# Four chained graph layers with layer norm: the first two products of the first group's first two graphs as float32 matmuls, one load from ScalarE's queue, and a new order of the first stretch

## The chip, the cores and the metric

The kernel runs on one core of a Trainium2 chip. The metric is the device time of one execution, in microseconds; the median of three runs is given. The engines are named as in the profile: PE (TensorE), DVE (VectorE), ACT (ScalarE), POOL (GpSimd) and SP (SyncE, which here issues nearly all loads and stores). They run their own instruction streams in order and meet at semaphores.

## The reference

There are 32 graphs of 256 nodes with 256 features; every graph has its own dense 256 x 256 adjacency matrix. Four graph layers follow each other, each as x = layernorm(x + layer(x)):

```
L0:  h = x W0 + b0;  y = (adj h) / rowsum(adj)
L1:  y = relu((adj x) W1) * mask(x has a nonzero)
L2:  A' = adj + I;  d = rsqrt(rowsum(A'));  y = relu((d A' d) x W2 + b2)
L3:  transition T from adj * exp(leaky_relu(s_j + s_i + ab)), rows normalised
     y = relu(x Wk0 + (T x) Wk1 + (T T x) Wk2 + bk)
```

The attention logits s of L3 come from x Wv and the two halves of aw; the kernel folds Wv, aw, bv and ab into two short vectors first. All is float32.

## The kernel before, in words

Graphs are worked on in groups of four (SLOTS = 4); `g` is the place of a graph in its group, `k` the number of the group. A graph's tiles are 128 x 512: two halves of 256 columns. The products of a graph have names. s1 is x W0, s2 is adj h, s3 is adj x1, s4 the product with W1, s5 the product of adj + I (scaled), s6 the one with W2, s7 a transposition, s8 to s11 belong to L3. Nearly every product is made of float32r matmuls in three parts: each operand is split into a high part (a copy, rounded to float32r) and a low part (the operand less its high part), and low x high, high x low and high x high are summed. With two halves of the rows and two of the contraction this is 12 matmuls of 256 columns (lines 264 to 280; `mm` on lines 268 to 270 and 278). ACT makes the high parts (`copy`, line 570), DVE or POOL the low parts. So s1 waits for both parts of xT and W0, s2 for both parts of h and of adj, s3 for both parts of x1 (`x1_hi`, `x1_lo`) and so on.

For the layer norm of L0 DVE reads the row sums of s2 from PSUM (`sums0`, line 1225), adds x with its bias (`first_x_bias`, 1324; `first_y0`, 1316), takes statistics (1213) and their scale (`variance_eps`, 1217); POOL takes the power (`first_power`, 941) and normalises (`norm0`, 958). The result X1 is what s3 multiplies.

The order of all instructions on every engine is written out by hand, with one list per engine for the first stretch (`first_iteration`: PE line 408, ACT 673, POOL 988, DVE 1353), one for the loop body and one for the last groups. The lists of the loop and of the end are the same before and after. In the first stretch the group 0 goes through s1 to s5, group 1 through s1; the loop begins with s6 of group 0. Ahead of it PE warms up with 20 transpositions of the identity (line 394). Within the first stretch PE also makes the attention vectors (`attention_vectors`, line 396: 12 float32 matmuls of 2 columns), for which ACT's queue issues four loads (`load_attention_vectors`, line 668: wvT, aw, bv and, as a broadcast to all partitions, ab). DVE takes the vectors up in `attention_constants` (1329) and splits the later weights in `weights_lo` (1342).

SP issues the loads of group 0 graph by graph: xT, adj, then the x of the graph before. Then come w1, the xT of group 1 (each after s1 has freed its tile), the later weights, and the broadcasts b2 and bk. ACT's queue issues W0 and the broadcast b0.

## Time and profile before

| | us |
|---|---|
| median of three runs | 554.5 |
| lowest, highest | 554.24, 556.11 |
| span of the profiled execution (its own time) | 554.9 |
| PE busy in it | 535.5 |

The span goes from the first to the last instruction of one profiled execution; no other time of that execution is given. Engine names with a q (ACTq, SPq) are an engine's queue of DMA issues. A line number is that of the instruction in the kernel; helpers such as `copy` or `mm` give one line to many steps, so that the tiles named beside it (out<-in) tell the step. PE's matmuls are pipelined: the distance between starts, not the length of one, tells what a matmul costs.

### The profile page before, as it was taken

How to read it: one execution, taken by the hardware profiler on the slowest of the kernel's cores; microseconds unless marked ns; L12 is line 12 of the kernel's file. 1: busy time of each engine (PE TensorE's matmuls, PEld its weight loads, DVE VectorE, ACT ScalarE, POOL GpSimd, SP SyncE). 2: the span in 40 equal slices, each digit the busy share in tenths (PEclk: the TensorE clock that was granted, in tenths of full speed). 3: DMA queues.
4: the chain of work that ended last, by engine and by line, in shares of the span. 5: the costliest groups of instructions: out<-in, count | busy, mean ns of one | idle time of the engine just before them, and what ended most of it. 6: DMA issues, size and time to landing. Idle time of an engine off the chain costs nothing.

```text
span 554.9 us, 12273 instructions
## 1 busy us (share of the span) xinstructions
PE 535.5 (96%) x4064; PEld 512.1 (92%) x4064; DVE 501.1 (90%) x1223; ACT 416.3 (75%) x927; POOL 459.2 (83%) x574
## 2 busy tenths in 40 slices
PE   7799999999999999999999999999999999999984
PEld 6699999999999999999999999999999998999873
DVE  4978989989999889999899899998999988799887
ACT  5468787697876879768885978868797687965665
POOL 4869998989988899888989899898998889582454
PEclk9989999999999999999999999999999999999998
DMA  8733011340132401323104311235004210100003
GB/s 289 237 130 111 23 40 41 133 158 12 38 111 78 151 19 38 113 95 113 38 19 151 120 50 38 72 98 170 19 19 132 76 58 2 58 20 2 0 1 151
DMA packets 25222, 44.73 MB, mean 81 GB/s; under 512 B 3184, under 2 KB 3824, under 8 KB 25200
## 3 DMA queue, kind: packets, MB, share of 16 engines
q1 hardware_dynamic: 24336, 43.79, 24.2%
q10 hardware_dynamic: 864, 0.66, 0.4%
q8 instruction: 12, 0.20, 0.1%
q14 instruction: 10, 0.08, 0.0%
HBM read 36.05 MB, written 8.39 MB: 80 GB/s over the span
## 4 chain that ended last, share of the span: by engine, by line
PE 83%; DVE 10%; DMA 2%; issue 2%; POOL 1%; ACT 1%; ACTq 0%; SPq 0%; POOLq 0%; DVEq 0%
PE pair L278 36%; PE ring L268 12%; PE ring L270 12%; PE ring L269 12%; PE pair L270 2%; PE pair L268 2%; PE pair L269 2%; PE ring L347 2%; DVE stats L1215 2%; DMA ab_bc<-ab_dram 1%; PE ring L371 1%; DVE ring L1297 1%; DMA xT_in<-xT_dram 1%; DVE nod_lo L1255 1%; DVE X L1303 1%
## 5 line engine op out<-in xcount | busy, mean ns | idle before, releaser
L653 ACT ACTIVATE X<-X,nmr,rstd 128x256 f32<-128x256 f32 x190 | 102.4, 592 | 47.0 <-POOL nmr L956 46.6
L939 POOL TENSOR_TENSOR rstd<-powin,minus_half 128x2 f32<-128x2 f32 (+1 forms) x124 | 103.5, 838 | 33.6 <-DVE nmean L1223 33.6
L1215 DVE BATCH_NORM_STATS2 stats<-X 128x6 f32<-128x512 f32 x128 | 89.7, 706 | 1.2
L268 PE MATMUL ring<-adj_hi,nod_lo 128*128 128x256 f32 x256 | 74.0, 289 | 2.6 <-DVE nod_lo L1250 1.7
L570 ACT ACTIVATE fea_hi<-ring 128x512 fp32r<-128x512 f32 x96 | 56.8, 593 | 24.1 <-PE ring L270 18.3
L270 PE MATMUL ring<-adj_hi,nod_hi 128*128 128x256 f32 x256 | 73.0, 285 | 0.0
L269 PE MATMUL ring<-adj_lo,nod_hi 128*128 128x256 f32 x256 | 72.9, 285 | 0.0
L268 PE MATMUL ring<-W_hi,fea_lo 128*128 128x256 f32 x256 | 72.3, 282 | 0.0
L270 PE MATMUL ring<-W_hi,fea_hi 128*128 128x256 f32 x256 | 71.7, 280 | 0.0
L269 PE MATMUL ring<-W_lo,fea_hi 128*128 128x256 f32 x256 | 71.4, 279 | 0.0
L1207 DVE TENSOR_TENSOR fea_lo<-ring,fea_hi 128x512 fp32r<-128x512 f32 x96 | 63.8, 682 | 8.1 <-ACT fea_hi L570 7.8
L969 POOL TENSOR_TENSOR tmp<-tmp,adj_in 128x512 f32<-128x512 f32 x32 | 46.6, 1467 | 19.5 <-ACT tmp L636 19.5
L268 PEld LDWEIGHTS ring<-adj_hi,nod_lo 128*128 128x128 f32 x256 | 49.5, 193 | 3.5 <-DVE nod_lo L1250 1.9
L269 PEld LDWEIGHTS ring<-adj_lo,nod_hi 128*128 128x128 f32 x256 | 49.6, 194 | 0.3
L270 PEld LDWEIGHTS ring<-adj_hi,nod_hi 128*128 128x128 f32 x256 | 49.6, 194 | 0.0
L268 PEld LDWEIGHTS ring<-W_hi,fea_lo 128*128 128x128 f32 x256 | 48.2, 188 | 0.2 <-DVE fea_lo L1207 0.2
L269 PEld LDWEIGHTS ring<-W_lo,fea_hi 128*128 128x128 f32 x256 | 48.1, 188 | 0.0
L270 PEld LDWEIGHTS ring<-W_hi,fea_hi 128*128 128x128 f32 x256 | 48.1, 188 | 0.0
L927 POOL TENSOR_TENSOR adj_lo<-adj_in,adj_hi 128x512 fp32r<-128x512 f32 x32 | 40.9, 1300 | 8.3 <-ACT adj_hi L570 8.3
L977 POOL TENSOR_TENSOR h_lo<-P,h_hi 128x512 fp32r<-128x512 f32 x32 | 39.3, 1230 | 9.9 <-ACT h_hi L570 9.9
L962 POOL TENSOR_SCALAR X<-X,nmean,rstd 128x256 f32<-128x256 f32 x64 | 42.3, 670 | 0.7 <-POOL rstd L943 0.5
L278 PE MATMUL pair<-WB_hi,fea_lo 128*128 128x512 f32 x128 | 41.7, 407 | 0.0
(124 smaller groups left out, 1907.5 us busy)
## 6 DMA issues: line engine op xcount, KB each, us to landing
adj_in<-adjT_dram SPq DMA_DIRECT2D x64, 256.0 KB, 2.8
xT_in<-xT_dram SPq DMA_DIRECT2D x32, 256.0 KB, 3.6
X<-x_dram SPq DMA_DIRECT2D x32, 256.0 KB, 2.6
out_dram<-X SPq DMA_DIRECT2D x32, 256.0 KB, 2.0
P<-wk_dram SPq DMA_DIRECT2D x3, 256.0 KB, 5.0
P<-w_dram SPq DMA_DIRECT2D x2, 256.0 KB, 5.7
X<-bk_dram SPq DMA_DIRECT2D x3, 128.0 KB, 5.3
P<-w_dram ACTq DMA_DIRECT2D x1, 256.0 KB, 3.9
```

Source lines behind the costliest of these rows:

```text
L268: mm(o, lhs(1, t, i), rhs(0, t), start=t == 0, stop=False)
L269: mm(o, lhs(0, t, i), rhs(1, t), start=False, stop=False)
L270: last = mm(o, lhs(0, t, i), rhs(0, t), start=False, stop=t == 1)
L278: last = mm(o, lhs(left, t, i), rhs(right, t), start=t == 0 and left == 1, stop=t == 1 and left == right)
L570: return nc.scalar.activation(dst, src, ACT.Copy)
L653: half = nc.scalar.activation(nodes(target)[:, t, :], nodes(source)[:, t, :], ACT.Identity, scale=rstd[l][g][:, t:t + 1], bias=nmr[l][g][: ...
L927: tt(adj_lo[g][:, :], adj_in[g][:, :], adj_hi[g][:, :], ALU.subtract).then_inc(adj_ready, 1)
L939: tt(rstd[l][g][:, 0:n], powin[l][g][:, 0:n], minus_half[:, 0:n], ALU.pow).then_inc(rstd_ready[l], 1)
L962: last = ts(nodes(X1[g])[:, t, :], nodes(X0[g])[:, t, :], nmean[0][g][:, t:t + 1], rstd[0][g][:, t:t + 1], ALU.add, ALU.mult)
L969: tt(tmp[g][:, :], tmp[g][:, :], adj3_in[g][:, :], ALU.mult).then_inc(al_ready, 1)
L1207: tt(fea_lo[g][:, :], ring[g][:, :], fea_hi[g][:, :], ALU.subtract).then_inc(ready, 1)
L1215: nc.vector.bn_stats(stats[l][g][:, :], by_turns(x3(g, last) if l == 3 else X[l][g])).then_inc(st_ready[l], 1)
```

## The change

EARLY = 2: the first two graphs of the first group go another way through s1 and s2. `early_s1` multiplies xT_in and W0 as they were loaded, as float32, in 4 matmuls instead of 12; `early_h` copies the result from PSUM to the tile X2 (made 4 columns wider, with ones in the columns that give the row sums); `early_s2` multiplies adj_in and that tile, again in 4 float32 matmuls. For these two graphs no low or high part of xT, and none of h, is made. The split of adj stays (s3 needs it), and `diag_sum`, which adds the identity to adj_in in place, waits for `early_s2` there. The split of W0 moves from ahead of the first stretch into it (`w0_hi`, `w0_lo`). The load of xT of graph 1 goes to ACT's queue, behind W0 and ahead of b0. SP's first loads are reordered, and so are the four lists of the first stretch. In the diff below, the counts of semaphores that change with the two graphs left out, and declarations, are cut.

```diff
@@ -230,12 +235,17 @@
         for g in range(SLOTS):
             store(g, k, left == 0)
 
-    for g in range(SLOTS):
-        for load in (load_xT, load_adj):
-            load(g, 0, before=False)
-        if g >= 1:
-            load_x(g - 1, 0, before=False)
-    load_x(SLOTS - 1, 0, before=False)
+    load_xT(0, 0, before=False)
+    load_adj(0, 0, before=False)
+    load_adj(1, 0, before=False)
+    load_xT(2, 0, before=False)
+    load_x(0, 0, before=False)
+    load_adj(2, 0, before=False)
+    load_xT(3, 0, before=False)
+    load_x(1, 0, before=False)
+    load_adj(3, 0, before=False)
+    load_x(2, 0, before=False)
+    load_x(3, 0, before=False)
     sp.dma_start(P0[1][:, 0:C], w1).then_inc(w1_loaded, 16)
     for g in range(SLOTS):
...
+    def product_of_floats(dst, lhs, rhs):
+
+        for i, o in enumerate(dst):
+            for t in range(2):
+                last = mm(o, lhs[:, t * N + i * P:t * N + (i + 1) * P], rhs[:, t, :], start=t == 0, stop=t == 1)
...
+    def early_s1(g):
+        pe.wait_ge(w0_loaded, 16)
+        pe.wait_ge(xT_loaded[g], 16)
+        bank = h_bank(g, True)
+        product_of_floats([bank[:, 0:N], bank[:, N:2 * N]], xT_in[g], W0_in).then_inc(s1_done, 1)
+
+    def early_s2(g):
+        pe.wait_ge(ones_ready, 1)
+        pe.wait_ge(adj_loaded[g], 16)
+        pe.wait_ge(first_h_ready, g + 1)
+        product_of_floats([pair[g % 2][:, i, 0:FA] for i in range(2)], adj_in[g], mixed(X2[g])).then_inc(s2_done, 1)
+
     def s1(g, kn, first=False):
         if first and kn == 0:
-            pe.wait_ge(first_xT_ready, g + 1)
+            pe.wait_ge(w0_ready, 1)
+            pe.wait_ge(first_xT_ready, g + 1 - EARLY)
...
     def first_iteration():
-        s1(0, 0, first=True)
-        s1(1, 0, first=True)
-        s2(0, 0, first=True)
-        s2(1, 0, first=True)
+        early_s1(0)
+        early_s1(1)
+        early_s2(0)
         s1(2, 0, first=True)
+        early_s2(1)
         s1(3, 0, first=True)
         s2(2, 0, first=True)
         s2(3, 0, first=True)
         s3(0, 0, first=True)
+        s3(1, 0, first=True)
         attention_vectors()
-        s3(1, 0, first=True)
         s3(2, 0, first=True)
         s4(0, 0)
         s4(1, 0)
@@ -427,8 +457,8 @@
         s4(3, 0)
         s1(2, 1, first=True)
         s1(3, 1, first=True)
+        s5(1, 0, first=True)
         s5(0, 0, first=True)
-        s5(1, 0, first=True)
         s5(2, 0, first=True)
         s5(3, 0, first=True)
...
     warm_up()
-    pe.wait_ge(w0_ready, 1)
     first_iteration()
...
+    def early_h(g):
+        act.wait_ge(s1_done, g + 1)
+        copy(mixed(X2[g])[:, :, 0:F], nodes(h_bank(g, True))).then_inc(first_h_ready, 1)
+
+    def w0_hi():
+        act.wait_ge(w0_loaded, 16)
+        copy(W0[0][:, :, :], W0_in).then_inc(w0_hi_ready, 1)
...
     def first_iteration():
-        xT_hi_part(0, 0)
+        w0_hi()
         adj_hi_part(0, 0, first=True)
-        xT_hi_part(1, 0)
+        early_h(0)
+        xT_hi_part(2, 0)
         adj_hi_part(1, 0, first=True)
-        h_hi_part(0, 0, first=True)
-        xT_hi_part(2, 0)
-        h_hi_part(1, 0, first=True)
+        early_h(1)
+        xT_hi_part(3, 0)
         adj_hi_part(2, 0, first=True)
-        xT_hi_part(3, 0)
         adj_hi_part(3, 0, first=True)
         h_hi_part(2, 0, first=True)
         h_hi_part(3, 0, first=True)
+        xT_hi_part(0, 1)
+        x1_hi(0, 0)
         load_attention_vectors()
-        xT_hi_part(0, 1)
+        from_ring(0, s3_done, 0, fea_hi, t1_hi_ready)
+        x1_hi(1, 0)
+        diag_hi(0, 0)
+        x1_sum(0, 0)
         xT_hi_part(1, 1)
+        w1_hi()
+        x1_hi(2, 0)
         xT_hi_part(2, 1)
-        w1_hi()
-        x1_hi(0, 0)
-        x1_hi(1, 0)
-        x1_hi(2, 0)
-        x1_sum(0, 0)
-        diag_hi(0, 0)
-        from_ring(0, s3_done, 0, fea_hi, t1_hi_ready)
+        from_ring(1, s3_done, 0, fea_hi, t1_hi_ready)
+        xT_hi_part(3, 1)
+        diag_hi(1, 0)
+        from_ring(2, s3_done, 0, fea_hi, t1_hi_ready)
+        x1_sum(2, 0)
+        x1_hi(3, 0)
         x1_sum(1, 0)
-        from_ring(1, s3_done, 0, fea_hi, t1_hi_ready)
-        x1_hi(3, 0)
-        from_ring(2, s3_done, 0, fea_hi, t1_hi_ready)
+        x1_sum(3, 0)
         weights_hi()
-        xT_hi_part(3, 1)
-        x1_sum(2, 0)
-        x1_sum(3, 0)
         from_ring(3, s3_done, 0, fea_hi, t1_hi_ready)
-        norm(1, 0, 0)
-        diag_hi(1, 0)
-        xd_hi(0, 0, first=True)
         diag_hi(2, 0)
         norm(1, 1, 0)
+        norm(1, 0, 0)
+        xd_hi(0, 0, first=True)
         xd_hi(1, 0, first=True)
         norm(1, 2, 0)
         xd_hi(2, 0, first=True)
...
     act.dma_start(W0_in, w0.rearrange("p (t f) -> p t f", t=2)).then_inc(w0_loaded, 16)
+    act.dma_start(xT_in[1][:, :], graph(xT, 1, 0)).then_inc(xT_loaded[1], 16)
     act.wait_ge(pool_c, 3)
     copy(absum[0][:, 0:1], minus_half[:, 0:1])
     act.dma_start(b0_bc[:, :], b0.to_broadcast([P, F])).then_inc(b0_loaded, 16)
-    act.wait_ge(w0_loaded, 16)
-    copy(W0[0][:, :, :], W0_in).then_inc(w0_hi_ready, 1)
...
-    def diag_sum(g, k):
+    def diag_sum(g, k, first=False):
         pool.wait_ge(adj_ready, count(g, k))
+        if first and g < EARLY:
+            pool.wait_ge(s2_done, g + 1)
         ident2 = ident[:, :].unsqueeze(1).to_broadcast([P, 2, P])
...
     def first_iteration():
         adj_lo_part(0, 0)
-        diag_sum(0, 0)
         adj_lo_part(1, 0)
+        diag_sum(0, 0, first=True)
         adj_lo_part(2, 0)
-        diag_sum(1, 0)
         first_power(0)
+        diag_sum(1, 0, first=True)
         adj_lo_part(3, 0)
         norm0(0, 0)
+        first_degree_power(0)
         first_power(1)
+        first_degree_power(1)
         norm0(1, 0)
-        first_degree_power(0)
-        first_degree_power(1)
         first_power(2)
         norm0(2, 0)
         xT_lo_part(0, 1)
         first_power(3)
+        diag_sum(2, 0)
         norm0(3, 0)
         xT_lo_part(1, 1)
+        first_degree_power(2)
         xT_lo_part(2, 1)
-        diag_lo(0, 0)
-        diag_sum(2, 0)
         xT_lo_part(3, 1)
         power(1, 0, 0)
+        diag_lo(0, 0)
+        masked(0, 0)
         power(1, 1, 0)
-        masked(0, 0)
+        mean_scale(1, 0, 0)
         masked(1, 0)
-        mean_scale(1, 0, 0)
         mean_scale(1, 1, 0)
         power(1, 2, 0)
-        first_degree_power(2)
+        diag_lo(1, 0)
+        masked(2, 0)
+        diag_lo(2, 0)
+        mean_scale(1, 2, 0)
         first_degree_power(3)
-        masked(2, 0)
-        diag_lo(1, 0)
-        mean_scale(1, 2, 0)
-        diag_lo(2, 0)
         power(1, 3, 0)
...
+    def w0_lo():
+        dve.wait_ge(w0_hi_ready, 1)
+        tt(W0[1][:, :, :], W0_in, W0[0][:, :, :], ALU.subtract).then_inc(w0_ready, 1)
...
     def first_iteration():
-        first_xT_lo(0)
-        first_xT_lo(1)
+        w0_lo()
+        first_xT_lo(2)
         first_x_bias(0)
-        h_lo_part(0, 0, first=True)
-        first_xT_lo(2)
-        h_lo_part(1, 0, first=True)
         sums0(0, 0)
         first_y0(0)
         statistics(0, 0, 0)
-        sums0(1, 0)
         variance_eps(0, 0, 0)
         first_xT_lo(3)
         first_x_bias(1)
+        h_lo_part(2, 0, first=True)
+        sums0(1, 0)
         first_y0(1)
-        h_lo_part(2, 0, first=True)
         statistics(0, 1, 0)
+        h_lo_part(3, 0, first=True)
+        sums0(2, 0)
         variance_eps(0, 1, 0)
         first_x_bias(2)
-        h_lo_part(3, 0, first=True)
-        sums0(2, 0)
+        x1_lo(0, 0)
         first_y0(2)
         statistics(0, 2, 0)
         variance_eps(0, 2, 0)
         first_x_bias(3)
-        x1_lo(0, 0)
+        sums0(3, 0)
         x1_lo(1, 0)
-        sums0(3, 0)
         first_y0(3)
         statistics(0, 3, 0)
         variance_eps(0, 3, 0)
@@ -1385,23 +1423,23 @@
         w1_lo()
         from_ring(0, t1_hi_ready, 0, t1_ready)
         from_ring(1, t1_hi_ready, 0, t1_ready)
+        mask_of_x1(0, 0)
+        from_ring(2, t1_hi_ready, 0, t1_ready)
         attention_constants()
+        y1(0, 0)
         x1_lo(3, 0)
-        from_ring(2, t1_hi_ready, 0, t1_ready)
-        y1(0, 0)
+        y1(1, 0)
         statistics(1, 0, 0)
-        y1(1, 0)
+        statistics(1, 1, 0)
+        mask_of_x1(1, 0)
         variance_eps(1, 0, 0)
-        statistics(1, 1, 0)
         y1(2, 0)
         variance_eps(1, 1, 0)
+        mask_of_x1(2, 0)
         statistics(1, 2, 0)
-        mask_of_x1(0, 0)
-        mask_of_x1(1, 0)
+        from_ring(3, t1_hi_ready, 0, t1_ready)
+        mask_of_x1(3, 0)
         variance_eps(1, 2, 0)
-        mask_of_x1(2, 0)
-        mask_of_x1(3, 0)
-        from_ring(3, t1_hi_ready, 0, t1_ready)
         weights_lo()
         y1(3, 0)
...
+    for g in range(EARLY):
+
+        last = nc.vector.memset(mixed(X2[g])[:, :, F:FA], 1.0)
+    last.then_inc(ones_ready, 1)
```

## Rows read from the trace of the kernel before

**Rows 1.** The page's busy times: us, share of the span, instructions of each engine.
```profile
PE 535.5 (96%) x4064; PEld 512.1 (92%) x4064; DVE 501.1 (90%) x1223; ACT 416.3 (75%) x927; POOL 459.2 (83%) x574
```

**Rows 2.** PE's waits, 46 to 500 us: who waited for whom, us, times, longest.
```profile
PE ring L268 <- DVE nod_lo L1255: 1.0, 1, 1.0
```

**Rows 3.** Chain of waits, 0 to 60 us: start, length, what.
```profile
19.24 7.74 DMA ab_bc<-ab_dram
```

**Rows 4.** PE's groups (busy us, mean ns), then the timeline (start, length), to 14 us.
```profile
L394 PE MATMUL pair<-ident 128*128 128x128 f32 x20 | 4.2, 404 | 1.5 <-POOL minus_half L1194 1.5
...
4.64 0.63 ACT L570 ACTIVATE W_hi<-P 128x512 fp32r<-128x512 f32 x1 [1.97 <-DMA P<-w_dram]
...
6.74 0.36 PE L268 MATMUL ring<-W_hi,xT_lo 128*128 128x256 f32 x1 [0.99 <-DVE xT_lo L1314]
...
8.11 0.28 PE L270 MATMUL ring<-W_hi,xT_hi 128*128 128x256 f32 x1
...
9.04 1.28 POOL L927 TENSOR_TENSOR adj_lo<-adj_in,adj_hi 128x512 fp32r<-128x512 f32 x1 [0.49 <-ACT adj_hi L570]
9.09 1.78 DVE L1327 TENSOR_TENSOR X<-X,b_bc 128x512 f32<-128x512 f32 x1
...
9.69 0.63 ACT L570 ACTIVATE xT_hi<-xT_in 128x512 fp32r<-128x512 f32 x1 [0.24 <-DMA xT_in<-xT_dram]
...
13.29 0.16 DVE L1228 TENSOR_SCALAR powin<-pair 128x2 f32<-128x2 f32 x1 [0.62 <-PE pair L278]
```

**Rows 5.** Timeline of 15 to 29 us.
```profile
15.61 1.09 POOL L943 TENSOR_TENSOR rstd<-powin,minus_half 128x2 f32<-128x2 f32 x1 [1.55 <-DVE nmean L1223]
...
17.89 0.35 ACTq L670 DMA_DIRECT2D P<-wvT_dram  x1
17.95 1.09 POOL L962 TENSOR_SCALAR X<-X,nmean,rstd 128x256 f32<-128x256 f32 x2
...
19.24 0.46 ACTq L671 DMA_DIRECT2D ab_bc<-ab_dram  x1
...
21.66 1.36 POOL L947 TENSOR_TENSOR rstd<-powin,minus_half 128x2 f32<-128x2 f32 x2
...
23.86 0.39 PE L268 MATMUL ring<-adj_hi,nod_lo 128*128 128x256 f32 x1 [1.66 <-DVE nod_lo L1250]
...
27.02 1.05 PE L402 MATMUL pair<-aw_sb,P 128*128 128x2 f32 x8 [1.48 <-DMA ab_bc<-ab_dram]
...
28.38 0.37 PE L268 MATMUL ring<-adj_hi,nod_lo 128*128 128x256 f32 x1
```

**Rows 6.** Timeline of 31 to 47 us, DVE and PE.
```profile
31.91 0.15 DVE L1332 COPY P<-pair 128x4 f32<-128x4 f32 x1
...
32.41 1.14 DVE L1250 TENSOR_TENSOR nod_lo<-X,nod_hi 128x512 fp32r<-128x512 f32 x1
33.67 0.69 DVE L1207 TENSOR_TENSOR fea_lo<-ring,fea_hi 128x512 fp32r<-128x512 f32 x1
...
36.44 1.28 DVE L1222 TENSOR_SCALAR powin<-stats 128x2 f32<-128x2 f32 x1
...
45.73 1.67 DVE L1255 SCALAR_TENSOR_TENSOR nod_lo<-X,rstd,nod_hi 128x256 fp32r<-128x256 f32 x4
...
46.66 0.39 PE L268 MATMUL ring<-adj_hi,nod_lo 128*128 128x256 f32 x1 [0.96 <-DVE nod_lo L1255]
```

**Rows 7.** Windows: stretch, us, busy by engine, mean granted PE clock, DMA, GB/s.
```profile
25.54:28.38 2.84, 1.36 (x12) 1.36 (x13) 2.73 (x6) 2.84 (x11) 2.49 (x3) 1.00 1.05 386
...
29.07:32.55 3.48, 3.48 (x19) 3.48 (x18) 1.18 (x5) 1.12 (x2) 3.48 (x5) 0.52 0.36 133
```

**Rows 8.** DMA issues: times, KB, median us to landing, 0 to 40 and 2.55 to 2.6.
```profile
b_bc<-b_dram ACTq DMA_DIRECT2D x1, 128.0 KB, 5.4
...
ab_bc<-ab_dram ACTq DMA_DIRECT2D x1, 0.5 KB, 7.7
...
X<-x_dram SPq DMA_DIRECT2D x1, 256.0 KB, 6.4
```

More of the change, by code:

```diff
@@ L29 @@
 WARM_UP = 20
+EARLY = 2
 FP = mybir.dt.float32
@@ L78, in build @@
         X1 = slots("X1_", C)
-        X2 = slots("X2_", C)
+        X2 = slots("X2_", 2 * FA)
         X3 = slots("X3_", C)
@@ L113, in build @@
         first_xb_ready, xb_ready = sem("first_xb_ready"), sem("xb_ready")
-        h_hi_ready, h_ready = sem("h_hi_ready"), sem("h_ready")
+        h_hi_ready, h_ready, first_h_ready = sem("h_hi_ready"), sem("h_ready"), sem("first_h_ready")
+        ones_ready = sem("ones_ready")
         deg_ready, z0_ready = sem("deg_ready"), sem("z0_ready")
@@ L156, in count, with split_count @@
             return SLOTS * k + g + 1
+        def split_count(g, k):
+            return count(g, k) - EARLY
         def nodes(tile):
@@ L182, in build, with graph @@
         C_LOADED = 16 * (len(c_loads) + 4)
+        def graph(dram, g, k):
+            return dram[bass.ds(k * SLOTS + g, 1)].rearrange("a p c -> (a p) c")
         block = ctx.enter_context(nc.Block())
@@ L188, in _ @@
         def _(sp):
-            def graph(dram, g, k):
-                return dram[bass.ds(k * SLOTS + g, 1)].rearrange("a p c -> (a p) c")
             def load_xT(g, kn, before=True):
@@ L271, in product @@
                 return last
+            def product_of_floats(dst, lhs, rhs):
+                for i, o in enumerate(dst):
+                    for t in range(2):
+                        last = mm(o, lhs[:, t * N + i * P:t * N + (i + 1) * P], rhs[:, t, :], start=t == 0, stop=t == 1)
+                return last
             def product_by_turns(dst, lhs, rhs):
@@ L308, in s2 @@
             def s2(g, kn, first=False):
-                pe.wait_ge(h_ready, count(g if first else min(2 * g + 1, 3), kn))
+                pe.wait_ge(h_ready, split_count(g if first else min(2 * g + 1, 3), kn))
                 pe.wait_ge(adj_ready, count(g, kn))
@@ L971, in xT_lo_part @@
             def xT_lo_part(g, kn):
-                pool.wait_ge(xT_hi_ready, count(g, kn))
+                pool.wait_ge(xT_hi_ready, split_count(g, kn))
                 tt(xT_lo[g][:, :], xT_in[g][:, :], xT_hi[g][:, :], ALU.subtract).then_inc(xT_ready, 1)
@@ L1209, in h_lo_part @@
             def h_lo_part(g, kn, first=False):
-                dve.wait_ge(h_hi_ready, count(g, kn))
+                dve.wait_ge(h_hi_ready, split_count(g, kn))
                 tt(mixed(h_lo[g])[:, :, 0:F], nodes(h_bank(g, first)), mixed(h_hi[g])[:, :, 0:F], ALU.subtract).then_inc(h_ready, 1)
@@ L1267, in y2b @@
                 dve.wait_ge(z2_ready, count(g, k))
-                stt(X2[g][:, :], ring[g][:, :], 0.0, X2[g][:, :], ALU.max, ALU.add).then_inc(y_ready[2][g], 1)
+                stt(X2[g][:, 0:C], ring[g][:, :], 0.0, X2[g][:, 0:C], ALU.max, ALU.add).then_inc(y_ready[2][g], 1)
             def p0(g, k):
@@ L1310, in norm3 @@
                 last.then_inc(x_ready[3][g], 1)
+            def w0_lo():
+                dve.wait_ge(w0_hi_ready, 1)
+                tt(W0[1][:, :, :], W0_in, W0[0][:, :, :], ALU.subtract).then_inc(w0_ready, 1)
             def first_xT_lo(g):
-                dve.wait_ge(xT_hi_ready, g + 1)
+                dve.wait_ge(xT_hi_ready, g + 1 - EARLY)
                 tt(xT_lo[g][:, :], xT_in[g][:, :], xT_hi[g][:, :], ALU.subtract).then_inc(first_xT_ready, 1)
@@ L1715, in _ @@
                 nc.vector.memset(mixed(h_lo[g])[:, :, F:FA].bitcast(FP), 0.0).then_inc(x3_free[g], 16)
-            dve.wait_ge(w0_hi_ready, 1)
-            tt(W0[1][:, :, :], W0_in, W0[0][:, :, :], ALU.subtract).then_inc(w0_ready, 1)
             first_iteration()
```

## The prediction, made before the changed kernel was run

> **What bounds the kernel now.** I read the page first: the span is 554.9 us and PE is busy for 535.5 of it [rows 1]. PE's waits come next. Between 46 and 500 us PE waits once, for 1.0 us, and that wait ends when s5(0) starts at 46.66 [rows 2, 6]. From there to 500 us the time is PE's own work, the change leaves that work alone, and so what the first stretch saves or loses until PE enters s5 is carried to the end. The chain of waits of the first 60 us gives the largest single wait in it: the load of ab, from 19.24 for 7.74 us [rows 3]. The timeline then says what each engine stands behind: s3(0) waits for x1_lo (1.66 us of idle), the attention vectors for the load of ab (1.48 us), and s5(0) for xd_lo (0.96 us) [rows 5, 6]. Last, the windows: from 29.07 to 32.55 the mean granted clock is 0.52, its lower level of 1.2 GHz [rows 7]. It fell after 2.84 us that held only idle time and the thin attention products, and half of those 3.48 us, 1.7, was lost by it.
>
> So the forecast is one difference: when does PE enter s5, against 46.66. I follow the path in five steps.
>
> **1. The f32 products.** A split product is 12 matmuls; the starts of s1(0)'s twelve lie between 6.74 and 8.11 [rows 4], and I use 1.4 us. The early ones are 4 f32 matmuls of 256 columns (258 in s2). No row has one. Below stands the f32 matmul of 2 columns in the attention vectors, 8 in 1.05 us [rows 5], 0.13 each. Above, a warm-up transpose's own mean length, 0.40 for 128 columns, as if none overlapped: 0.8 for 256 [rows 4]. The nearest row is the warm-up's rate, same type, same engine, directly ahead: 20 of 128 columns in 4.2 us, 0.21, so 0.42 for 256 and 1.7 us a product. That is 0.3 more than the split product; four make 1.2 us more PE work, in a stretch where PE has idle time.
>
> The Trainium skill (FP8 and Floating Point Precision, TensorE Precision Notes) speaks against the edit on PE: a true float32 product is four passes through the array. By it a product would be 16 passes of 0.117 (1.4 by 12), 1.9 us; the three on the early path would end 0.6 us later, still ahead of the DVE work that step 2 waits for, and the dearest end of the range (0.8) would be out.
>
> **2. Up to the first normalised tile.** Warm-up ends at 5.6 to 5.7; W0 has landed at 4.6 [rows 4]. early_s1(0) then runs 5.6 to 7.3 instead of 6.74 to 8.4; its copy (0.63, the length of ACT's copies [rows 4]) ends at 8.1. early_s1(1) fills 7.3 to 9.0, early_s2(0) runs to 10.7, s1(2) to 12.1, early_s2(1) to 13.8. The sums of s2(0) were read on DVE at 13.29 before [rows 4]. What DVE has ahead of them is first_x_bias(0). x(0) landed 6.4 us after its issue at 2.58, at 8.98 [rows 8]; xT(2), which came 0.7 later (9.69 [rows 4]), now has its place in the queue, and x(0) comes at 9.7. The split of xT(2) ends on DVE at 10.3. There the same conflict waits as before: the bias addition of 9.09 took 1.78 us beside POOL's adj_lo (9.04 for 1.28) and ended 0.55 after it [rows 4]. Alone I take 0.7, so 11.0; held by POOL's adj_lo(1) of 10.2 to 11.5 it ends at 12.0. I take it as held. The sums move from 13.29 to 12.0, and first_power(0), 2.3 us behind them (15.61 [rows 5]), to 14.3. norm0(0) ended 3.4 us after that start (17.95 + 1.09 - 15.61 [rows 5]); diag_sum(1) now lies between, with half as many elements as adj_lo's 1.28 some 0.7, so 4.1: norm0(0) ends at 18.4 instead of 19.04.
>
> The Trainium skill (SBUF - State Buffer, "SBUF: two separate sides") calls the port pair that VectorE and GpSimd share an exclusive lock. The 1.78 us fits it. By it diag_sum(0), which now stands right behind adj_lo(1) on POOL, could take the pair once more, and all behind the bias addition would come 0.7 us later.
>
> **3. s3(0) and s3(1).** x1_hi(0) now follows at once (18.45 to 19.1; before it stood behind three xT copies and w1), x1_lo(0) ends on DVE, behind first_x_bias(2), at 20.0, and s3(0) runs 20.05 to 21.45. It started at 23.86: 3.8 us gained. s3(1) is moved ahead of the attention vectors. For its tile POOL has, after norm0(0), a degree power (0.68, half of 1.36), a power of 1.09, another 0.68 and norm0(1) of 1.09 [rows 5], to 21.95; the copy, behind from_ring(0), ends at 22.85 and the subtraction at 23.5. s3(1) runs 23.6 to 25.0, with 2.15 us of idle ahead of it. It started at 28.38: here the gain is 4.8 us.
>
> **4. The attention loads.** This is where the gain is given back. The four loads were issued behind h_hi(3) at 17.89 [rows 5]; now they stand behind x1_hi(0), which waits for norm0(0). They are issued at 18.45, the load of ab 1.35 later (19.24 - 17.89) at 19.8. It took 7.7 us; the other small broadcast from ScalarE's queue, b0, took 5.4 [rows 8]. SP's loads, beside which ab came in, wait for s1(3), which ended just ahead of 17.89 and now ends at 16.3 (xT(3) is split on DVE by 14.8, then 1.4): they are further on when ab is issued. I take the middle, 6.6: landed at 26.5, ends 25.2 and 27.5. PE waits 1.5 us at the attention vectors, as before. They take 1.36 (27.02 to 28.38 [rows 5]); s3(2) ends at 29.3.
>
> **5. From there to s5.** DVE is the bound, with no gap left: s3(2), ACT's copy (0.85 with the handover), from_ring(2) on DVE at 30.2. Before, 12.06 us lay between that subtraction and xd_lo(0) (33.67 to 45.73 [rows 6]). attention_constants (31.91 to 32.41) and x1_lo(3) (0.6 unheld) move into this stretch, 1.1 together; out of it goes, wholly or not, the 1.1 us for which a two-column powin was held beside POOL (1.28 against some 0.15). I take half: 12.06 + 1.1 - 0.55 = 12.6, xd_lo(0) at 42.8 [rows 6]. PE's order has s5(1) first now, so xd_lo has to end for two graphs (4 instructions, 1.67) instead of one: s5 at 44.5. PE has nine products between s3(2) and s5, 12.6 us, and has been waiting since 41.9.
>
> The sum: 46.66 - 44.5 = 2.1 us less, with the clock left high. Span 554.9 - 2.1 = 552.8. The span stands 0.4 above the median of the three runs, 554.5, so I carry the difference over: **552.4 us**. A ceiling for any gain: the idle times named above (1.66, 1.48, 0.96) and the clock's 1.7 are 5.8 us, less 1.2 for the f32 products, 4.6.
>
> The other edits cost nothing on the path. Two memsets stand at DVE's start, where it waits for W0's copy of 4.64. The xT(1) load on ScalarE's queue takes 0.4 us of issue while ACT waits for W0 [rows 4]. diag_sum's new waits are over (10.9 and 14.0) when POOL reaches them; if not, adj_lo and first_power queue behind.
>
> **Rivals.**
> *The clock falls again* (553.7). After the change PE has 2.9 us (25.0 to 27.9) with only idle time and thin products, against the 2.84 before which it fell [rows 7]. For it: nearly the same pattern. Against: ab may land a microsecond earlier. Price: s3(2) and s4(0) at half rate, 1.7 in all, of which 1.3 lies ahead of DVE's y1; gain 0.8.
> *The loads land early* (551.1). If ab takes b0's 5.4, the attention vectors start 1.2 earlier, the idle stretch is shorter than the one before which the clock fell, and if POOL doesn't hold DVE in step 5 either, the gain is 2.1 + 1.2, 3.3, near 3.4 with the handovers.
> *The loads become the bound* (556.9, slower). One mechanism: their issue hangs on norm0(0) now. If an f32 matmul costs 0.8, three products on the way end 4.6 later, sums0(0) 3.5 later (DVE was 1.1 behind anyway), norm0(0) ends at 21.9, ab with its own 7.7 lands at 31.1, 4.6 behind step 4, and s5 starts 2.4 later than before. It decides from norm0(0) at 19.5 with ab at 7.7 (no gain), or 21.2 (slower by over 0.3%). For it: everything up to norm0(0) stands in one row of waits. Against: the warm-up's rate.
>
> **How the numbers follow.** Forecast 0.40, clock 0.33, early 0.12, loads as the bound 0.15. A change under 0.3%, 1.66 us, can't be told from none. Faster: 0.38 of the forecast, all of the early case, 0.02 of the clock's: 0.52. Slower: 0.13, nearly all of the last case. Same: the rest, 0.35, most of it the clock's. The forecast's own range is 551.4 to 553.4 (0.5 either way from the held DVE steps, 0.5 from ab). The whole range goes from just below the early case, 550.6, to 555.6, part of the way into the slower one.
>
> **What would show it.** Step 1: the early matmuls 0.42 apart, s1(0) ending at 7.3. Step 2: norm0(0) ending near 18.4. Step 3: s3(0) at 20, s3(1) at 23.6. Step 4: the attention vectors near 26.5, after a wait for ab. Step 5: s5(1) at 44.5 behind xd_lo, and no PE wait after it. It is wrong if the attention vectors start later than 28, if the clock falls, or if PE waits anew behind s5.

## The result

Runs of the changed kernel took 584.07 to 590.27 us, median 589.31 (4 runs), against 554.5 for the kernel before beside them: a ratio of 1.0584, 95% interval 1.0542 to 1.0627 (the two medians alone give 1.063). The forecast was 552.4 with a range of 550.6 to 555.6. The profiled execution took 589.72 us, its span is 587.5.

The page's busy times after, in the form of [rows 1]:

```profile
PE 549.3 (93%) x4048; PEld 517.8 (88%) x4048; DVE 528.2 (90%) x1221; ACT 415.8 (71%) x925; POOL 456.1 (78%) x574
```

VectorE does two instructions fewer and is busy 27 us longer. PE's waits from 46 to 500 us, the view of [rows 2], which held one wait of 1.0 us (columns: us in total, times, longest):

```profile
PE ring L278 <- DVE nod_lo L1287: 9.4, 6, 2.2
PE ring L278 <- DVE nod_lo L1292: 8.5, 6, 1.7
PE ring L401 <- DVE P L1309: 1.6, 2, 0.8
```

So the time is not lost in the stretch that was reordered, but in the loop of six iterations, where no line of the change stands. Windows that run from one pass of GpSimd's y0(3,k+1) to the next show it pass by pass, two of before and then the five of after (us, PE busy and instructions, mean granted clock, DMA share, GB/s):

```profile
73.40:138.81 65.41, 65.41 (x506) 1.00 0.25 81
138.81:204.27 65.46, 65.46 (x506) 1.00 0.25 80
```

```profile
72.73:145.36 72.63, 68.65 (x506) 0.98 0.23 73
145.36:215.18 69.82, 67.14 (x506) 1.00 0.23 75
215.18:284.99 69.81, 67.12 (x506) 1.00 0.24 75
284.99:357.58 72.59, 68.64 (x506) 0.98 0.24 72
357.58:430.07 72.49, 68.52 (x506) 0.98 0.23 72
```

The first y0(3) comes 0.67 us earlier than before (72.73 for 73.40), and five passes then take 357.3 us for 327.1. PE was never idle in a pass of before. Now VectorE is late for it. In three of the passes the granted clock also falls, to 0.50 for 3.4 us; these passes are 2.8 us longer than the other two (72.6 for 69.8), and PE's own work takes 1.5 of that (68.65 for 67.14).

From the start of the loop up to that first y0 VectorE's rows of the two traces run side by side, 0.65 to 0.67 us apart. There they part. The timelines of before and after (start, length, what):

```profile
73.32 0.17 DVE L1222 TENSOR_SCALAR powin<-stats 128x2 f32<-128x2 f32 x1
...
73.40 0.16 DVE L1223 TENSOR_SCALAR nmean<-stats 128x2 f32<-128x2 f32 x1
73.40 1.31 POOL L932 TENSOR_TENSOR X<-X 128x512 f32<-128x512 f32 x1
```

```profile
72.65 0.17 DVE L1259 TENSOR_SCALAR powin<-stats 128x2 f32<-128x2 f32 x1
...
72.73 1.30 POOL L967 TENSOR_TENSOR X<-X 128x512 f32<-128x512 f32 x1
...
73.04 1.02 DVE L1260 TENSOR_SCALAR nmean<-stats 128x2 f32<-128x2 f32 x1 [0.22 <-issue]
```

nmean is the second instruction of variance_eps(0,2,k+1), two columns wide; the POOL instruction is y0(3,k+1). Before, the two start within 15 ns of each other, VectorE first. After, nmean comes late "<-issue", with nothing that the profile shows ahead of it, y0 is first, and nmean ends only when y0 does. Some 3.9 us further on the nmean of variance_eps(0,3) falls into the next collision, in the second pass for 2.05 us (DVE):

```profile
148.99 0.45 DVE L1259 TENSOR_SCALAR powin<-stats 128x2 f32<-128x2 f32 x1
149.35 2.05 DVE L1260 TENSOR_SCALAR nmean<-stats 128x2 f32<-128x2 f32 x1
```

From there VectorE is some 2 us later against y0 than before: its next addition (P<-pair,bk_bc) starts 5.96 us behind y0 in that pass (151.32 less 145.36), and 3.90 in the first pass of before (77.30 less 73.40).

The experiments ask three questions. Is that tie the cause? What makes nmean late, if the loop's lines are the same? And is there more than one tie?

### The profile page after: what moved, and what is told of

Same layout as the page of the kernel before. It is cut to its first block, busy times and chain, and to the rows that moved or that the text cites. A ratio compares the mean times of both kernels' runs of the same rounds, so it can differ in the third digit from the quotient of the medians.

```text
span 587.5 us, 12247 instructions
## 1 busy us (share of the span) xinstructions
PE 549.3 (93%) x4048; PEld 517.8 (88%) x4048; DVE 528.2 (90%) x1221; ACT 415.8 (71%) x925; POOL 456.1 (78%) x574
## 4 chain that ended last, share of the span: by engine, by line
DVE 47%; PE 42%; issue 6%; DMA 2%; ACT 1%; POOL 1%; ACTq 0%; SPq 0%; DVEq 0%; POOLq 0%
PE pair L295 17%; DVE stats L1252 8%; PE ring L278 7%; PE ring L279 7%; PE ring L280 7%; DVE fea_lo L1244 4%; DVE nod_lo L1292 4%; DVE ring L1334 3%; DVE nmean L1260 3%; DVE P L1326 2%; DVE X L1283 2%; DVE X L1340 2%; DVE powin L1259 2%; DVE mask L1278 2%; DVE alpha_lo L1270 2%
## 5 line engine op out<-in xcount | busy, mean ns | idle before, releaser
L974 POOL TENSOR_TENSOR rstd<-powin,minus_half 128x2 f32<-128x2 f32 (+1 forms) x124 | 98.5, 797 | 42.9 <-DVE nmean L1260 42.9
L278 PE MATMUL ring<-adj_hi,nod_lo 128*128 128x256 f32 x256 | 75.5, 295 | 19.8 <-DVE nod_lo L1287 11.3
L1004 POOL TENSOR_TENSOR tmp<-tmp,adj_in 128x512 f32<-128x512 f32 x32 | 43.4, 1366 | 40.9 <-ACT tmp L673 40.9
L278 PE MATMUL ring<-W_hi,fea_lo 128*128 128x256 f32 x256 | 73.5, 287 | 0.4
L997 POOL TENSOR_SCALAR X<-X,nmean,rstd 128x256 f32<-128x256 f32 x64 | 45.6, 722 | 0.4 <-POOL rstd L978 0.2
```

What stands on the lines that cost most here:

```text
L278: mm(o, lhs(1, t, i), rhs(0, t), start=t == 0, stop=False)
L974: tt(rstd[l][g][:, 0:n], powin[l][g][:, 0:n], minus_half[:, 0:n], ALU.pow).then_inc(rstd_ready[l], 1)
L997: last = ts(nodes(X1[g])[:, t, :], nodes(X0[g])[:, t, :], nmean[0][g][:, t:t + 1], rstd[0][g][:, t:t + 1], ALU.add, ALU.mult)
L1004: tt(tmp[g][:, :], tmp[g][:, :], adj3_in[g][:, :], ALU.mult).then_inc(al_ready, 1)
```

## The experiments

Times are medians; "before" is the kernel before beside them (554.6 to 555.9). A pass is one loop iteration, y0(3) to y0(3). "Place" is the number of nmean(0,2) in VectorE's compiled instruction stream, counted from zero (two more than its number among the trace's rows, in every run). In the kernel before the loop's 180 instructions stand behind 128 others, so an instruction added or left out ahead of the loop moves the whole loop.

### Is it the register instructions of the loop?

The change counts the first two graphs elsewhere (split_count is count less 2), so that other semaphore values share registers and a few register instructions of the loops of PE, VectorE and GpSimd move. a_counts gives the changed kernel its old counts back; b_counts gives the kernel before the new ones.

```
a_counts:  def split_count(g, k): return count(g, k)   # early steps also raise xT_hi_ready, h_hi_ready, h_ready
b_counts:  h_lo_part, xT_lo_part, s2: wait for count(g, k) - 2; the first two graphs use semaphores of their own
```

> The changed kernel with its first stretch as it is, but the early products counted in the old semaphores, so that the loop body of every engine issues the same instructions, register instructions too, as the kernel before. Theory R (the changed register instructions of the loop decide who gets the tie between VectorE's nmean(0,2) and GpSimd's y0(3)): nmean ahead of y0 again, 553.9 us (554.5 less the 0.6 gained by 46 us). Rival E (the first stretch hands the loop over in another phase): the tie still falls to y0 in every iteration, 584 to 590 us.

> The kernel before with its first stretch as it is, but the first two graphs counted in semaphores of their own, so that the loop body of every engine issues the same instructions as the changed kernel's. Theory R: nmean(0,2) loses the tie with y0(3), 580 to 590 us. Rival E (first stretch): 554.5 us.

Measured: a_counts 556.9 us (ratio 1.0000, 0.9974 to 1.0026; one of its ten runs took 2970 us and has no trace), b_counts 555.53 (0.9996, 0.9971 to 1.0021). Each theory met one of the two and missed the other: the new counts don't make the old kernel slow, and the old counts make the new one fast. What both fast kernels have in common with before, and the changed kernel has not, is the spacing of powin and nmean: 0.076 to 0.083 us in all six passes, where the changed kernel has 0.387 in the first and 0.153 to 0.164 in the others. The places of nmean are 195 before, 192 in a_counts, 196 in b_counts, 193 in the changed kernel.

### Is it the tie?

```
a_y0late:  xT_lo_part(0, k + 2); + pool.memset(spare[:, :], 0.0); y0(3, k + 1)
b_nmlate:  ts(powin...); + nc.vector.memset(spare[:, :], 0.0); ts(nmean...)     # variance_eps(0, 2, k + 1)
```

> The changed kernel with one small memset (128x1) of GpSimd ahead of y0(3,k+1) in the loop, which makes y0 late by some 0.05 to 0.1 us, more than the 10 to 15 ns by which the tie was won before. Theory T (the tie of nmean(0,2) and y0(3) is the cause of the 33 us): nmean lasts 0.16 us again, 553 to 556 us. Rival S (the tie is only one sign of a loop that runs in another way; SBUF addresses or instruction fetch are the cause): 580 to 590 us.

> The kernel before with one small memset (128x1) of VectorE between powin and nmean of variance_eps(0,2,k+1) in the loop, which makes nmean some 0.06 us late, so that y0(3) gets ahead. Theory T: nmean is held 1.0 to 1.3 us in each of the 6 iterations and the kernel takes 580 to 590 us. Rival S: 554.5 plus at most 6 times 0.1, 555 us.

a_y0late took 585.3 us: the memset made y0 late by only 0.04, nmean was late by 0.077, and all six ties were lost. Not enough to tell T from S. b_nmlate took 560.72 (1.0061, 1.0023 to 1.0100), between the two forecasts, and its passes say why. The memset made nmean some 8 ns late, not 60. Two of six ties were lost by that (passes of 68.63 and 68.62 us), four were won (65.42 to 65.46 for the three passes that have an end). First a lost one, then a won one (timeline of b_nmlate):

```profile
70.79 1.29 POOL L933 TENSOR_TENSOR X<-X 128x512 f32<-128x512 f32 x1
70.80 1.31 DVE L1226 TENSOR_SCALAR nmean<-stats 128x2 f32<-128x2 f32 x1
...
208.04 0.16 DVE L1226 TENSOR_SCALAR nmean<-stats 128x2 f32<-128x2 f32 x1
208.04 1.31 POOL L933 TENSOR_TENSOR X<-X 128x512 f32<-128x512 f32 x1
```

In the lost one nmean starts 8 ns behind y0, in the won one 6 ns ahead. So in the kernel before, with nothing else changed, the tie is worth 3.2 us a pass, and nanoseconds decide it.

### Is it the place in the instruction stream?

b_at193 takes two semaphore waits that are always met out of the part ahead of VectorE's loop of the kernel before; a_at192 takes one out of the changed kernel; a_at195 and a_at194 add two memsets and one to it.

```
b_at193, a_at192:  variance_eps(1, 3, 0) and, in b_at193, (1, 2, 0): - dve.wait_ge(w0_ready, 1)
a_at195, a_at194:  + nc.vector.memset(spare[:, 0:1], 0.0)      # at VectorE's start, twice and once
```

> The kernel before, with nothing of the change, but two semaphore instructions fewer ahead of VectorE's loop (a wait that is always met is left out of variance_eps(1,2,0) and (1,3,0)), so that nmean(0,2) of the loop stands as instruction 193 of VectorE's stream, as in the changed kernel (195 before, 192 and 196 in the two runs with exchanged counts, all three fast). Theory F (at instruction 193 the stream of VectorE is late by 77 ns each time it passes, whatever stands there, and that loses the tie with y0(3)): nmean 0.153 us after powin, held over 1 us in each iteration, 575 to 590 us. Rival E (the changed first stretch is needed): 554 to 556 us.

> The changed kernel with one such semaphore instruction fewer ahead of VectorE's loop (in variance_eps(1,3,0)): nmean(0,2) is instruction 192, the loop body keeps the changed kernel's register instructions. Theory F: the tie is won again, 553.9 us (554.5 less 0.6). Rival E, and rival R that wants the register instructions of the kernel before: 584 to 590 us.

> The changed kernel with two memsets (128x1, on a tile that nothing reads) more at VectorE's start: nmean(0,2) is instruction 195, as in the kernel before. Theory F: 553.9 us, in spite of two instructions more. Rivals E and R: 584 to 590 us.

Measured: b_at193 571.34 (1.0281, 1.0239 to 1.0323); a_at192 556.92 (1.0014, 0.9985 to 1.0044); a_at195 555.32 (0.9995, 0.9957 to 1.0032). Theory F holds in all three as to the way it goes; b_at193 is below its range, and the two others are 1.4 and 3.0 us above the 553.9. The kernel before becomes slow with two instructions less, and the changed one fast with one less or two more. The tie in b_at193:

```profile
139.16 0.17 DVE L1223 TENSOR_SCALAR powin<-stats 128x2 f32<-128x2 f32 x1
139.25 1.30 POOL L932 TENSOR_TENSOR X<-X 128x512 f32<-128x512 f32 x1
139.32 1.25 DVE L1224 TENSOR_SCALAR nmean<-stats 128x2 f32<-128x2 f32 x1
```

> The changed kernel with one memset (128x1) more ahead of VectorE's loop: nmean(0,2) is instruction 194 and powin(0,2), which follows a semaphore instruction that waits for the statistics, is 193. Theory F, strict (the instruction at 193 is late each time): powin 77 ns late, nmean with it, the tie lost, 584 to 590 us. Rival F2 (the delay passes while the engine waits for the statistics anyway; only an instruction that follows at once shows it): 554 to 557 us.

a_at194 took 583.8 us. Now powin is instruction 193 and it is powin that is late and held, while nmean behind it has its 0.15 us again:

```profile
143.97 1.30 POOL L968 TENSOR_TENSOR X<-X 128x512 f32<-128x512 f32 x1
144.01 1.28 DVE L1260 TENSOR_SCALAR powin<-stats 128x2 f32<-128x2 f32 x1 [0.23 <-DVE stats L1253]
145.20 0.15 DVE L1261 TENSOR_SCALAR nmean<-stats 128x2 f32<-128x2 f32 x1
```

So whatever stands at 193 is late, also behind a wait for semaphores; F2 falls. In the kernel before, the semaphore instruction that waits for the statistics stands there, and nothing shows.

Two more put 62 and 126 semaphore instructions ahead of VectorE's first product of the kernel before.

> The kernel before with 62 semaphore instructions more ahead of VectorE's first product: nmean(0,2) at 257, which is 193 plus 64. If late instructions stand every 64 (Theory F64): iterations of 67 to 70 us, 569 to 577 us plus up to 3 us for the pads. If every 128 or 256 (F128, F256): iterations of 65.4 us, 554 to 559 us.

> The kernel before with 126 semaphore instructions more ahead of VectorE's first product: nmean(0,2) at 321, which is 193 plus 128. F64 and F128: iterations of 67 to 70 us, 569 to 577 us plus up to 5 us for the pads. F256: iterations of 65.4 us, 554 to 561 us.

At 257 the passes take 65.39 to 65.44 us and nmean is not late. What the kernel loses (560.52 us in all) it loses ahead of the loop: in the profiled run, the longest of nine, the first y0(3) moved from 73.4 to 82.9 us, more than the 3 us foreseen for the pads, and the granted clock was 0.50 there for two stretches of 10.2 us. At 321 the passes take 68.58 to 70.16, nmean comes 0.39 us behind powin in the first and 0.13 to 0.15 in the others, and the kernel takes 587.56, with a start as late. That speaks for one late place every 128 instructions; only the distances 64 and 128 were tried. The Trainium skill (Advanced Engine Details and Errata, ISA Cache) states lines of 256 instructions for the instruction cache, and a block size that can be set for each engine. If a late place is the start of such a block, which no run here shows, VectorE's block is 128 long, as the next late place comes 128 on; the measurement decides. The view of DMA queues gives the instructions' own loads (packets, MB, share of 16 engines), for the first 120 us of the changed kernel; from 120 to 470 us no such line is left:

```profile
q8 instruction: 6, 0.10, 0.4%
q14 instruction: 6, 0.05, 0.1%
```

So in the later passes no instruction is loaded over DMA, and yet some 77 ns are lost each time. What the chip does in them no run here shows.

### A second tie

b_at193 loses the first tie six times and takes 571, the changed kernel takes 589. Their second passes (67.3 and 69.8 us) differ in one event: VectorE's alpha_lo(3) against GpSimd's first q_lo (h_lo<-P). b_at193, then the changed kernel, each in its second pass:

```profile
163.15 0.16 DVE L1281 TENSOR_SCALAR rinv<-pair 128x2 f32<-128x2 f32 x1 [0.17 <-PE pair L278]
...
164.34 0.68 DVE L1234 TENSOR_TENSOR alpha_lo<-tmp,alpha_hi 128x512 fp32r<-128x512 f32 x1
164.36 1.72 POOL L977 TENSOR_TENSOR h_lo<-P,h_hi 128x512 fp32r<-128x512 f32 x1
```

```profile
169.35 0.16 DVE L1317 TENSOR_SCALAR rinv<-pair 128x2 f32<-128x2 f32 x1 [0.17 <-PE pair L295]
...
170.48 1.21 POOL L1012 TENSOR_TENSOR h_lo<-P,h_hi 128x512 fp32r<-128x512 f32 x1
170.54 1.69 DVE L1270 TENSOR_TENSOR alpha_lo<-tmp,alpha_hi 128x512 fp32r<-128x512 f32 x1
```

Against y0 the rinv of s10 comes at 23.91 us in the one (163.15 less 139.25, from the unrounded times) and 23.99 in the other, and PE released it. Where do PE's 79 ns come from? The first three guesses: the loops' register instructions (G), the first stretch (H), PE's place in its own stream (P).

```
bc_at193:  b_counts, with three waits of the kind left out in b_at193 left out (place 193)
ac_at193:  a_counts, with one memset at VectorE's start (place 193)
a_pe29:    the changed kernel, + 29 semaphore instructions ahead of early_s1(0) on PE
```

> The first stretch of the kernel before with the exchanged counts (all loops issue the changed kernel's register instructions) and nmean(0,2) at instruction 193 of VectorE's stream (three semaphore instructions left out ahead of the loop). Theory F: slow, at least the 571 us of the kernel before with nmean at 193. Theory G (the rest, 571 to 589, is a second tie, VectorE's alpha_lo(3) against GpSimd's q_lo, won by 20 ns there and lost in the changed kernel where TensorE's s10 comes 79 ns later; that phase is set by the loops' register instructions): 584 to 590 us. Rival H (the phase is set by the changed first stretch): 567 to 575 us.

> The changed first stretch with the old counts (all loops issue the register instructions of the kernel before) and one memset (128x1) more ahead of VectorE's loop, so that nmean(0,2) is instruction 193. Theory F: slow again, 567 us or more, though one instruction less it was fast (556.9). Theory G: 567 to 575 us. Rival H: 584 to 590 us.

> The changed kernel with 29 semaphore instructions more ahead of TensorE's first product (waits that are met already), so that TensorE's loop starts at the place in its stream that it has in the kernel before (the float32 products had shortened the part ahead of it by 29); VectorE's nmean(0,2) stays at 193. Theory P (the second tie, VectorE's alpha_lo(3) against GpSimd's q_lo, is lost with the changed first stretch because another place of TensorE's stream falls on a late instruction): alpha_lo(3) lasts 0.68 us in every iteration, 567 to 577 us in all. Rival H2 (it is another consequence of the first stretch): alpha_lo(3) lasts 1.7 us in most iterations, 580 to 590 us.

bc_at193 took 575.99 and never lost the second tie; ac_at193 took 586.11 and lost it in four of six passes; so register instructions are out. a_pe29 took 584.58 and lost it in four: PE's place is out too. What was left was in PE's own rows. In the step of 24 products W x fea ahead of s10, the first and the last start (b_at193, then after):

```profile
157.18 0.37 PE L268 MATMUL ring<-W_hi,fea_lo 128*128 128x256 f32 x1
...
159.96 0.28 PE L270 MATMUL ring<-W_hi,fea_hi 128*128 128x256 f32 x1
```

```profile
163.29 0.37 PE L278 MATMUL ring<-W_hi,fea_lo 128*128 128x256 f32 x1
...
166.14 0.28 PE L280 MATMUL ring<-W_hi,fea_hi 128*128 128x256 f32 x1
```

2.78 us against 2.85, at a full clock in both: 120.5 and 123.7 ns from start to start. That points at one more part of the change that is not in the order of work at all: X2's tiles grew from 512 to 516 columns, and every tile behind them in SBUF moved by up to 128 bytes.

```
bx_at193:  b_at193 with X2 = slots("X2_", 2 * FA)
a_x2end:   the changed kernel with X2 allocated behind all other tiles
```

> The kernel before with nmean(0,2) at 193 (the 571 us kernel) and of the change only X2's wider tiles (516 columns for 512), which move every tile behind X2 by up to 128 bytes in SBUF. Theory A (the second tie is lost because some matmuls whose tiles have moved take 3.3 ns longer each: the 24 W x fea products of one step come every 123.7 ns in the kernels with the wide X2 and every 120.5 ns in the others, 77 ns over the step, and TensorE's s10 is late by that): 123.7 ns, alpha_lo(3) 1.7 us in most iterations, 580 to 590 us. Rival H3 (the changed order of the first stretch): 120.5 ns, alpha_lo(3) 0.68 us, 568 to 576 us.

> The changed kernel with X2 as the last tile of SBUF: the tiles that stood behind it move by 8192 bytes down instead of 128 bytes up; nmean(0,2) stays at 193. Theory A, if the low bits of the address make the 3.3 ns: 120.5 ns, alpha_lo(3) 0.68 us in every iteration, 567 to 577 us. Rival H3: 123.7 ns, alpha_lo(3) 1.7 us in most iterations, 580 to 590 us.

Both go as theory A has it, though bx_at193 loses half of the ties and not most. bx_at193, the old first stretch with wide tiles, took 583.57 us (1.0473, 1.0386 to 1.0559) and lost the second tie in three of six passes (72.64 us each of those that were timed, 68.7 the others). a_x2end, the whole change without the shift, took 575.61 (1.0363, 1.0294 to 1.0432) and never lost it. The step's first and last start, bx_at193 and then a_x2end:

```profile
165.65 0.37 PE L268 MATMUL ring<-W_hi,fea_lo 128*128 128x256 f32 x1
...
168.49 0.28 PE L270 MATMUL ring<-W_hi,fea_hi 128*128 128x256 f32 x1
```

```profile
159.64 0.37 PE L278 MATMUL ring<-W_hi,fea_lo 128*128 128x256 f32 x1
...
162.41 0.28 PE L280 MATMUL ring<-W_hi,fea_hi 128*128 128x256 f32 x1
```

Over all profiles, kernels that lose the first tie in every pass and have the narrow X2 or X2 at the end never lost the second (24 passes of four kernels); those with X2 wide in its place lost it in 25 of 36. Pass by pass it goes with the rate of the step. In 27 of these 36 passes the two instructions start within 70 ns of each other: 25 ran the step at 122.5 to 123.7 ns and were lost, two (one each of a_at194 and a_pe29) ran it at 121.0 and were won. In the other nine alpha_lo(3) starts 0.35 us ahead. Of the 24 passes with X2 narrow or at the end 11 are as close, and all were won, by 12 to 28 ns. So the place of the tiles does not fix the rate alone; what made five of the 66 passes of all eleven profiles with the wide X2 in its place run the step faster than 123.6 ns is open.

### A margin in place of a tie

GpSimd's mean_scale(2,3,k), 0.2 us, can run ahead of y0(3,k+1) as well as behind it. a_swap does that in the changed kernel. best1 adds place 195 and issues the attention loads earlier. b_best does both orders in the kernel before.

```
-                y0(3, k + 1)
                 mean_scale(2, 3, k)
+                y0(3, k + 1)
best1, b_best:   load_attention_vectors() moved up, behind adj_hi_part(3, 0, first=True)
```

> The changed kernel, nmean(0,2) still instruction 193, but GpSimd's mean_scale(2,3,k) (0.2 us) runs ahead of y0(3,k+1) instead of behind it, so that y0 starts some 0.15 us later, more than the 77 ns that nmean is late. Theory T (what costs the time is that y0 holds nmean for over 1 us): nmean done ahead of y0, 553 to 556 us; the earlier small memset moved y0 by 0.04 us only and lost. Rival S (the late instruction alone, or something else of the loop): 580 to 590 us.

> The changed kernel with nmean(0,2) at instruction 195, mean_scale(2,3,k) ahead of y0(3,k+1) (some 0.15 us between nmean and y0 in place of 10 to 15 ns) and the attention loads issued from ScalarE right behind adj_hi(3,0) in place of x1_hi(0,0). Theory T: loop iterations of 65.5 us without one lost tie. If the wait for ab (2.2 us) and the fall of the clock behind it go, 551.5 to 553 us; if the earlier loads delay the x loads as much (Rival L), 555 to 556 us.

> The kernel before with two orders changed: mean_scale(2,3,k) ahead of y0(3,k+1) on GpSimd (0.15 us between nmean and y0 in place of 10 to 15 ns), and the attention loads issued right behind adj_hi(3,0). If a lost tie now and then is what lifts runs of the kernel before from 554.4 to 556 and 559 us, 553 to 555 us; if not, 555 to 556 us.

a_swap took 564.13 us (1.0132, 1.0080 to 1.0184), outside both forecasts. In its first pass nmean is late by 0.31 us and loses; in the five others it is late by 77 ns and the 0.15 us are enough:

```profile
74.37 1.30 POOL L967 TENSOR_TENSOR X<-X 128x512 f32<-128x512 f32 x1
74.52 1.17 DVE L1260 TENSOR_SCALAR nmean<-stats 128x2 f32<-128x2 f32 x1 [0.22 <-issue]
...
143.15 0.17 DVE L1260 TENSOR_SCALAR nmean<-stats 128x2 f32<-128x2 f32 x1
143.23 1.29 POOL L967 TENSOR_TENSOR X<-X 128x512 f32<-128x512 f32 x1
```

The pass behind the lost tie takes 68.86 us, the next 65.47. Theory T stands: nmean is still at 193, and only the tie was changed. The profiled run is the shortest of four (561.54); the others took 561.61 to 578.85, and whether they lost more ties is not shown, as they have no trace.

best1 took 555.61 (0.9982, 0.9958 to 1.0006), no difference that can be told: Rival L's number, and all its passes are 65.5. b_best took 554.27 (0.9970, 0.9948 to 0.9992). Its gain is not a lower floor: twelve runs lie between 554.11 and 555.03, the kernel before beside them between 554.1 and 559.03. In its profile nmean is 0.17 us ahead of y0:

```profile
136.22 0.16 DVE L1223 TENSOR_SCALAR nmean<-stats 128x2 f32<-128x2 f32 x1
136.39 1.29 POOL L932 TENSOR_TENSOR X<-X 128x512 f32<-128x512 f32 x1
```

b_best is 0.3% ahead of the kernel before and far ahead of the changed one. Its time falls in the range that was set for a tie lost now and then as the cause of the scatter of before, but the record speaks for the clock ahead of the loop. Of the 78 runs of the kernel before beside the experiments, the 15 of 558 us and more have a mean granted clock of 0.987 to 0.993, the 19 under 555 us 0.995 to 0.998, and the twelve of b_best 0.996 to 0.998; b_nmlate's profile lost two ties at 0.996. In the profiles with every tie won, the span less the first y0(3) is 481.3 to 481.9 us: they differ only ahead of that y0, where the clock fell to 0.50 for 10.2 us in a_counts, for 3.4 in before and best1, and not in b_best. The longer runs have no trace, and which of b_best's two orders takes the scatter out was not separated; best1 has both on the new first stretch and still lies between 553.35 and 557.27. X2 at the end together with the margin was not tried.

## Why the prediction was wrong

**The step that failed is the first one, the frame.** "From there to 500 us the time is PE's own work, the change leaves that work alone, and so what the first stretch saves or loses until PE enters s5 is carried to the end." PE did its own work there without waiting because VectorE won a tie by 3 to 15 ns in each pass. The change moved the loop's nmean(0,2) by two places in VectorE's stream and the loop's tiles by up to 128 bytes in SBUF, and neither is a line of the loop. In place of the 0.67 us that was still gained at the first y0(3), the span grew by 32.6 us (587.5 for 554.9). None of that is in a rival: all three rivals end before s5. The sign was on record as a watch point ("if PE waits anew behind s5"), but with no mechanism and no chance. The chances given to faster (0.52) and to same (0.35) rest on that frame.

**Step 1 held.** The two early s1 products run from 5.62 to 9.08 us, 1.73 each; the estimate was 1.7, and the upper bound of 0.8 a matmul is out. The rule of the Trainium skill that was weighed there (FP8 and Floating Point Precision, TensorE Precision Notes) gave 1.9; the trace is nearer to the warm-up's rate. By four passes it is 0.108 us a pass (1.73 by 16), so the miss lies in the 0.117 that was taken for a pass and does not refute the four.

**Step 2 held.** The bias addition was held for 1.78 us, to 11.79 (12.0), and norm0(0) ended at 18.15 (18.4).

**Step 3 held.** s3(0) started at 19.73 (20.05), s3(1) at 23.28 (23.6).

**Step 4 was short by 0.6.** The attention vectors started at 27.07 (26.5), after a wait of 2.1 us for ab (1.5): ab took 6.2 us from its issue, near the 6.6 assumed, but it was issued at 20.86 for 19.8. The first of the four was on time (18.18 for 18.45); that of bv_sb then held ScalarE's queue for 1.80 us, and from the first issue to ab's 2.68 passed instead of 1.35.

**Step 5 missed, as the first rival said it would.** The clock fell again at 29.3 us, to 0.50 from 29.6 to 32.5, [rows 7] one more time. xd_lo(0) came at 44.35 for 42.8 and s5 at 46.07 for 44.5: the gain at s5 was 0.6, near the clock rival's 0.8, not 2.1.

**And that gain was one profile against one profile.** The start of xd_lo(0) over the profiles with the old first stretch and no pads (the kernel before, b_counts, b_nmlate, b_at193, bc_at193, bx_at193) lies between 42.90 and 46.12, in the ten with the new one (best1 left out) between 41.88 and 45.84. The 45.73 of [rows 6] was one of the later ones, as the clock had fallen ahead of it [rows 7]: of those six old profiles two have a fall ahead of the loop (45.73 and 46.12), the four others lie at 42.90 to 43.98. The span of 554.9 belongs to a slower execution than the median of 554.5: on every run of record the span is 1.7 to 2.2 us under the time of the same execution (587.5 for 589.72). So the 0.4 that the sum carried over compares two executions. With the new first stretch nine of the ten have a fall ahead of the first y0(3). With the ties won, the changed kernel stands at 555.32 to 556.92 beside 555.67 and 555.86: the new first stretch by itself is worth nothing that can be measured.

The lock was cited in step 2, for the first stretch only. The Trainium skill (SBUF - State Buffer, "SBUF: two separate sides") also says, of the VectorE instructions that need the pair, that whichever of the two starts first gets it for its whole instruction. The traces agree: in 114 passes of 19 profiles (all but a_at194, where powin takes nmean's part) nmean(0,2) is held exactly when it starts behind y0(3), the closest won 3 ns ahead, the closest lost 1 ns behind. Read that way, the two rows of 73.40 above were the warning, and they could be had before the change was run.

## What to carry to other kernels

Before calling a loop "left alone", look in its trace for starts of VectorE and GpSimd within some tens of ns of each other, and price the lost tie: here 0.16 us of work became 1.3, and a pass of 65.4 us 2 to 5 us longer. A pass that depends on such a tie is changed by whatever moves code or tiles, an added semaphore ahead of the loop included, so compare kernels only after giving the tie a margin. A swap of two neighbours on GpSimd gave it 0.17 us at no cost that the runs show.

## What the runs showed of the hardware

- VectorE's instructions 193 and 321 of the stream start late at each pass, 0.31 us the first time and some 60 to 90 ns each later time (at 193 0.152 to 0.164 from powin to nmean for 0.076, at 321 0.134 to 0.145); 192, 195, 196 and 257 don't.
- With the tiles behind X2 moved by up to 128 bytes the 24 W x fea products of one step come every 123.6 to 123.7 ns in 61 of 66 passes (121.0 to 122.6 in the rest), for 120.5 to 120.7 unmoved; moved by 8192 bytes they come every 120.5 to 120.7. Which tile and which bits of the address matter was not tried.
- A two-column instruction of VectorE that loses the pair lasts 1.0 to 2.05 us for 0.16.
- Once VectorE is late, the clock can fall in the loop: in the first pass PE stood idle for 2.23 us up to 86.05, and from 87.3 the granted clock was 0.50 for 3.4 us. Passes of 72.6 us have a mean of 0.98, those of 69.8 with the same two ties lost 1.00.
